# Five moves in one pipeline: where the residual, the gated rows and the ranks of a routed block are computed

## The chip, the core and the metric

The kernel runs on one core of a Trainium2 chip. A core has five engines that run at the same time and meet at semaphores: TensorE (PE, with its weight loads PEld), VectorE (DVE), ScalarE (ACT), GpSimd (POOL) and SyncE (SP), which only issues DMAs here. Each engine takes its own instructions strictly in the order in which they are written. The metric is the time of one execution on the device in microseconds.

## The reference

The block has 16 batches of 256 tokens of 128 numbers. Cut to what matters:

```python
h = layernorm(x) * (1 + ca) + sa                  # sa, ca, ga, sb, cb, gb from silu(c) @ wmod
q, k = relu(h @ Wq.T) / scale, relu(h @ Wk.T) / scale     # 16 heads of 8
v, u = h @ Wv.T, silu(h @ Wu.T)
o = q @ (k.T @ v)                                 # per batch and head, no softmax
x = x + ga * ((norm_of_each_head(o) * u) @ Wo.T)  # residual
h = layernorm(x) * (1 + cb) + sb
expert, weight = argmax and max of softmax(h @ gate_w)    # 8 experts, one per token
x = x + gb * weight * (gelu(h @ w1[expert] + b1[expert]) @ w2[expert] + b2[expert])
```

The kernel computes the expert only for its own tokens: each token's row is scattered into a table in DRAM, region by region of the experts, and the table is then read back in tiles of 128 rows.

## The kernel before

**Turns.** The 16 batches go through a software pipeline of nine steps (0 to 8). Turn i does step s for batch i - s, so that a full turn works on nine batches at once; there are 24 turns (0 to 23), turns 8 to 15 are a loop of four turns run twice, and from turn 20 on the first expert tiles are mixed in. `Turn` gives the batch, `b(step)`, and the buffer, `slot(step)`. The order within a turn is written out by hand for each engine, in a function `turn(t)` of each engine's block; nothing reorders it. The steps are:

- step 0: statistics of x (DVE). Step 1: the root that gives one over the standard deviation.
- step 2: `xn` (ACT), its transposes (PE), `hT` (ACT), the products for k, v, u in `kvu_ps` and for q in `qT_ps` (PE).
- step 3: k, v, q and tanh of u are taken from PSUM (ACT, L589 to L592), `silu_u` (DVE, L804), k times v (PE, L1102), `kv_sb` (DVE), the product with q (PE, L1155), its square `sq` and its copy `att_sb` (ACT).
- step 4: the sums of squares per head go into the root; `gain` is silu times the root (POOL, L488), `gated` is `att_sb` times `gain` (DVE, L901), and two transposes of it (PE, L1176).
- step 5: `gatedT` (ACT, L596), then PE adds x (a product with the identity, L1113) and the projection (L1116) in PSUM, `x2_sb` (ACT, L623) and its statistics (DVE).
- step 6 and 7: the root again, `xn2` (ACT), transposes, `h2T` (ACT), logits (PE, L1170); POOL copies x2, the gate and the token number into `rows`.
- step 8: the best expert as a one-hot row (DVE), ranks within the batch (PE, L1142 to L1146), `place` and the count so far in `next_row` (DVE, L862 to L870), `row_no`, and two scatters (POOL, L523).

**The root.** One chain of eight dependent DVE instructions (links 0 to 7, `root(link)`) serves three batches of a turn: the statistics of step 1 and 6 and the 32 head norms of step 4. Its last link writes `inv`. Other DVE work stands between the links; `silu_u` stands between links 2 and 3. From `inv` and the means DVE makes `shift` (L889), which ACT's `xn` of the next turn needs. POOL's `gain` waits for the same turn's `inv`.

**The same step in the next turn.** What PE transposes in step 4 at the end of a turn, ACT takes as `gatedT` in step 5, in the next turn.

**Behind the turns** 39 expert tiles run, three buffers deep: rows are loaded by SP, transposed, multiplied, put through Gelu, multiplied again and scattered to the output.

In these lines stands the order that the change touches most, ACT's and DVE's around `tanh_u` and `inv`:

```python
nc.scalar.activation(tanh_u[...], kvu_ps[:, :, 2 * D:3 * D], ACT.Tanh, scale=0.5).then_inc(tanh_done, 1)   # L592
...
sc.wait_ge(gatedT_ready, b + 1)                                                                            # step 5
nc.scalar.activation(gatedT[...], gatedT_ps, ACT.Copy).then_inc(gatedT_done, 1)                            # L596
```

Of the kernel before, what the change touches and what calls it, by code (L numbers as in the profile page):

```python
# [27 lines left out]
P = 128  # L28
# [16 lines left out]
RING = 4  # L45
# [18 lines left out]
PLAN_LATE = ((1, 2), (3, 4), (5,), (6,))  # L64
GROUP = 4
# [38 lines left out]
LAPS = (BATCHES - FILL + RING - 1) // RING  # L104


def at(t, turn):

    return t.loop is None and t.first == turn


def turns(eng, body, first=0):

    for i in range(first, FILL):
        body(Turn(i))
    with eng.Fori(0, LAPS) as lap:
        for r in range(RING):
            body(Turn(FILL + r, lap))
    for i in range(FILL + RING * LAPS, BATCHES + STEPS):
        body(Turn(i))  # L120


def adaln_block(nc, x, Wq, Wk, Wv, Wu, Wo, gate_w, w1, b1, w2, b2, c, wmod, out):
# [4 lines left out]
    with ctx:  # L128
# [61 lines left out]
        qT = sb("qT", [P, PAIR, SEQ])  # L190
        k_sb = sb("k_sb", [P, PAIR, T, D])
# [10 lines left out]
        x2_sb = sb("x2_sb", [P, RING, T, D])  # L202
# [5 lines left out]
        onehot = sb("onehot", [P, RING, T, EXPERTS], BF16)  # L208
# [12 lines left out]
        rows = sb("rows", [P, RING, T, ROW])  # L221
# [82 lines left out]
        x2_put = sem("x2_put")  # L304
# [5 lines left out]
        place_step, row_no_done = sem("place_step"), sem("row_no_done")  # L310
        scattered = [sem(f"scattered{s}") for s in range(RING)]
# [19 lines left out]
        def _(sp):  # L331
# [61 lines left out]
            for s in range(RING):  # L393
                sp.wait_ge(scattered[s], 16 * (T * (BATCHES // RING) + 1))
# [12 lines left out]
        def _(pool):  # L407
# [35 lines left out]

            nc.gpsimd.memset(b2_rows[:, :], 0.0).then_inc(b2_step, 1)
# [37 lines left out]
            def turn(t):  # L482
                if t.live(4):
# [6 lines left out]
                        inv[:, t.slot(0), HEAD_LO:NRM].unsqueeze(2).to_broadcast([P, T * HEADS, HD]), ALU.mult).then_inc(gain_done, 1)  # L490
                if at(t, ZERO_TURN):
# [4 lines left out]
                if t.live(7):  # L496

                    b, s = t.b(7), t.slot(7)
                    if isinstance(b, int) and b == 0:
                        for slot in range(RING):  # L500
                            pool.wait_ge(scattered[slot], 16)
                    if not (isinstance(b, int) and b < RING):
                        pool.wait_ge(scattered[s], 16 * (T * t.lap(7) + 1))
                    nc.gpsimd.tensor_copy(rows[:, s, :, ROW_TOK:ROW_TOK + 1].rearrange("p t o -> p (t o)"),
                                          token_no[:, bass.ds(b, 1), :].rearrange("p o t -> p (o t)")).then_inc(token_put, 1)
                    if isinstance(b, int) and b == 0:
                        pool.wait_ge(gate2_spread[0], 16)
                    if t.loop is not None and t.first == FILL:
                        for g in range(1, GROUPS):
                            pool.wait_ge(gate2_spread[g], 16)  # L510
                    wait_apart(pool, x2_done, b + 1, pool_passed)
# [731 lines left out]
```

## Time and profile before

| | us |
|---|---|
| median of 3 runs (205.04 to 206.65) | 206.0 |
| the profiled execution | 206.41 |
| its span, first to last instruction | 204.7 |
| PE busy in the span | 174.6 (85%) |
| DVE busy | 146.3 (72%) |
| ACT busy | 141.3 (69%) |
| POOL busy | 109.6 (54%) |

The busy share is a mean over two stages. Up to about 106 us the turns run, from there to 130 us the last turns and the first tiles overlap, and from 134 to 192 us the expert tiles follow each other at about 2 us each. The granted clock of TensorE is 1.00 of full speed but for 3.4 us around 107 us and for the end, where it is 0.50. In a timeline a row gives the start and the length of an instruction; if its engine was idle before it, the length of that and what ended it stand in brackets. Instructions of one engine overlap by some tens of nanoseconds, so the step from one start to the next tells more than a length.

### The profile page before, as it was taken

Reading aid. Unit: us, or ns where it says so; the run is one execution under the profiler, and the core shown is the slowest. Engines: PE = TensorE matmul, PEld = TensorE weight load, DVE = VectorE, ACT = ScalarE, POOL = GpSimd, SP = SyncE. Lnnn points to the kernel's source line nnn. Section 1 sums busy time; section 2 is a strip of 40 time slices with the busy share of each in tenths; the row PEclk is TensorE's granted clock in tenths of the full one; section 3 lists DMA queues with packets and bytes.
Section 4 is the critical chain, followed back from the end, with each engine's and each line's share of the span. In section 5 each row is a group of like instructions: output and inputs, shape, how many; then the busy total and the mean of one; then the engine's idle time right before and its main releaser. Section 6 shows DMA issues by size and latency. Waiting matters only on the chain.

```text
span 204.7 us, 6233 instructions
## 1 busy us (share of the span) xinstructions
PE 174.6 (85%) x1313; PEld 148.7 (73%) x1314; DVE 146.3 (72%) x813; ACT 141.3 (69%) x461; POOL 109.6 (54%) x172
## 2 busy tenths in 40 slices
PE   0878888899999999999676889999999999999800
PEld 0644556677777777777566679799999999999700
DVE  1785799989999999899977889665646546556310
ACT  2235756899999999998687846566676766767400
POOL 8212383337665666665874667654635445445430
PEclk9999999999999999999978999999999999999975
DMA  5618487305555455522783233277666454200000
GB/s 161 192 42 225 148 290 141 88 2 182 183 180 179 142 180 180 181 81 95 245 263 100 77 116 111 74 188 196 187 173 170 140 144 115 68 25 30 15 0 0
DMA packets 22297, 27.17 MB, mean 133 GB/s; under 512 B 2727, under 2 KB 18737, under 8 KB 22272
## 3 DMA queue, kind: packets, MB, share of 16 engines
q1 hardware_dynamic: 18240, 16.75, 30.1%
q0 software_dynamic: 3744, 10.01, 13.7%
q8 instruction: 9, 0.15, 0.3%
q14 instruction: 16, 0.13, 0.3%
q10 hardware_dynamic: 288, 0.13, 0.2%
HBM read 16.85 MB, written 10.48 MB: 134 GB/s over the span
## 4 chain that ended last, share of the span: by engine, by line
PE 41%; DVE 21%; ACT 17%; issue 9%; DMA 4%; POOL 2%; DVEq 1%; SPq 1%; ACTq 0%; POOLq 0%
PE ps L1073 14%; PE ps L1085 13%; ACT xn L583 3%; PE ps L1125 3%; ACT hT L600 2%; ACT h2T L627 2%; DMA wmod_sb<-in_L_wmod_dram 2%; ACT xn L605 2%; PE ps L1059 2%; DVE err L740 2%; ACT k_sb L589 1%; PE ps L1116 1%; ACT v_sb L590 1%; DVE gated L901 1%; PE ps L1102 1%
## 5 line engine op out<-in xcount | busy, mean ns | idle before, releaser
L565 ACT ACTIVATE actT<-ps,b1T 128x128 f32<-128x128 f32 x156 | 44.7, 367 | 26.3 <-PE ps L1073 25.4
L478 POOL DMA_INDIRECT out_dram<-res,dst_no x39 | 38.7, 991 | 33.7 <-DVE res L979 23.3
L1073 PE MATMUL ps<-tT,w_tile 128*128 128x128 f32 x312 | 43.3, 281 | 0.3 <-DVE w_tile L966 0.3
L1085 PE MATMUL ps<-w_sb,actT 128*128 x312 | 41.9, 277 | 1.1 <-DVE scaled L976 0.7
L523 POOL DMA_INDIRECT row_table<-rows,row_no x32 | 32.3, 1009 | 19.7 <-POOL rows L513 9.0
L1085 PEld LDWEIGHTS ps<-w_sb,actT 128*128 128x128 f32 x312 | 37.9, 192 | 2.5 <-issue 2.4
L1073 PEld LDWEIGHTS ps<-tT,w_tile 128*128 128x128 f32 x312 | 39.3, 196 | 0.5 <-issue 0.4
L966 DVE COPY w_tile<-w_sb 128x512 f32 x36 | 15.5, 431 | 19.3 <-PE ps L1073 12.3
L488 POOL TENSOR_TENSOR gain<-silu_u,inv 128x256 f32<-128x256 f32 x16 | 10.0, 626 | 23.4 <-DVE inv L752 23.4
L583 ACT ACTIVATE xn<-x_sb,shift,inv 128x128 f32<-128x128 f32 (+1 forms) x32 | 14.0, 488 | 2.9 <-DVE shift L889 2.7
L1125 PE MATMUL ps<-wkvuT,hT 128*128 128x384 f32 x32 | 14.2, 528 | 1.5 <-ACT hT L600 1.3
L605 ACT ACTIVATE xn<-x_sb,shift,inv 128x128 f32<-128x128 f32 x32 | 14.4, 516 | 0.0
L1161 PE MATMUL ps<-wkvuT,hT 128*128 128x384 f32 x32 | 13.6, 509 | 0.0
L974 DVE TENSOR_TENSOR dst_no<-got,skip 128x1 uint32<-128x1 f32 x39 | 6.2, 160 | 10.2 <-PE ps L1087 6.0
L976 DVE SCALAR_TENSOR_TENSOR scaled<-ps,got 128x128 f32<-128x128 f32 x39 | 13.4, 343 | 0.0
L979 DVE TENSOR_TENSOR res<-scaled,got 128x128 f32<-128x128 f32 x39 | 11.6, 297 | 1.3
L1102 PE MATMUL ps<-v_sb,k_sb 128*128 128x128 f32 x64 | 11.1, 296 | 1.3 <-ACT v_sb L590 0.5
L558 ACT ACTIVATE tT<-ps 128x128 f32<-128x128 f32 x39 | 11.3, 290 | 1.2 <-PE ps L1059 1.2
L1170 PEld LDWEIGHTS ps<-ident_gate,h2T 128*128 128x128 f32 x64 | 9.6, 193 | 3.6 <-ACT h2T L627 0.7
L1102 PEld LDWEIGHTS ps<-v_sb,k_sb 128*128 128x128 f32 x64 | 8.3, 190 | 4.6 <-ACT v_sb L590 3.9
L1155 PE MATMUL ps<-kv_sb,qT 128*128 128x128 f32 x64 | 10.8, 291 | 0.8 <-DVE kv_sb L826 0.7
L1059 PE MATMUL ps<-ident_gate,got 128*128 128x128 f32 x39 | 11.0, 281 | 0.5 <-DMA got<-row_table 0.4
(184 smaller groups left out, 419.4 us busy)
## 6 DMA issues: line engine op xcount, KB each, us to landing
got<-row_table SPq DMA_DIRECT2D x39, 193.0 KB, 2.7
w_sb<-in_L_ffn_w_dram SPq DMA_DIRECT2D x16, 256.0 KB
row_table<-got POOLq DMA_DIRECT2D x4, 386.0 KB, 3.7
gateB<-mod_rows SPq DMA_DIRECT2D x4, 256.0 KB, 5.2
x_sb<-in_L_attn_x_dram SPq DMA_DIRECT2D x1, 1024.0 KB, 8.4
gate2B<-mod_rows SPq DMA_DIRECT2D x4, 256.0 KB, 5.1
out_dram<-res,dst_no POOLq DMA_INDIRECT x39
x_sb<-in_L_attn_x_dram SPq DMA_DIRECT2D x1, 512.0 KB, 4.8
```

What stands on the lines that cost most here:

```text
L478: nc.gpsimd.indirect_dma_start(out=out_rows, out_offset=bass.IndirectOffsetOnAxis(ap=dst_no[:, s:s + 1], axis=0), in_=res[:, s, :], in_off ...
L523: nc.gpsimd.indirect_dma_start(out=table, out_offset=bass.IndirectOffsetOnAxis(ap=row_no[:, s, n:n + 1], axis=0), in_=rows[:, s, n, :].bit ...
L565: last = nc.scalar.activation(actT[:, s, ch * P:(ch + 1) * P], hid_ps[:, k % PAIR, ch * P:(ch + 1) * P], ACT.Gelu, bias=b1T[:, bass.ds(e * ...
L583: nc.scalar.activation(xn[:, s % PAIR, n, :], x_sb[:, bass.ds(b, 1), n, :].rearrange("p o d -> p (o d)"), ACT.Identity, scale=inv[:, ip, L ...
L605: nc.scalar.activation(xn2[:, s % PAIR, n, :], x2_sb[:, s, n, :], ACT.Identity, scale=inv[:, ip, LN2_LO + n:LN2_LO + n + 1], bias=shift[:, ...
L966: nc.vector.tensor_copy(w1_tile[:, s, :], w1_sb[:, bass.ds(e * FF, FF)]).then_inc(w1_done, 1)
L1059: nc.tensor.transpose(tT_ps, got[:, k, ROW_H:ROW_H + D], ident[:, :]).then_inc(tT_ready, 1)
L1073: last = nc.tensor.matmul(hid_ps[:, k % PAIR, ch * P:(ch + 1) * P], w1_tile[:, s, ch * P:(ch + 1) * P], tT[:, s, :], start=True, stop=True)
L1085: nc.tensor.matmul(y, actT[:, s, ch * P:(ch + 1) * P], w2_sb[:, bass.ds(e * FF + ch * D, D)], start=(ch == 0), stop=False)
L1102: last = nc.tensor.matmul(kv_ps, k_sb[:, s % PAIR, n, :], v_sb[:, s % PAIR, n, :], start=(n == 0), stop=(n == T - 1))
L1125: nc.tensor.matmul(kvu_ps[:, 0, :], hT[:, s % PAIR, 0:P], wkvuT[:, :], start=True, stop=True)
L1161: nc.tensor.matmul(kvu_ps[:, 1, :], hT[:, s % PAIR, P:2 * P], wkvuT[:, :], start=True, stop=True).then_inc(kvu_ready, 1)
```

## The change

The work is the same; five things move.

- **gated** goes from DVE to POOL, behind `gain`, with a wait on `gain` itself, and **gatedT** on ACT stands ahead of what is taken from `kvu_ps`.
- **Residual**: PE no longer adds x in PSUM and ACT no longer copies the sum. DVE adds `proj_ps` and `x_sb` right into `rows`, between `kv_sb` and link 5 of the root; `proj_ps` has two halves. POOL's copy of x2 goes. The projection stands ahead of k times v on PE.
- **Ranks**: each partition keeps a tally of the tokens that it has sent to each expert, a 128x8 reduction on DVE per batch (it starts at the expert's region). Three matmuls with it give the whole row number in PSUM, so that `place` and the addition to `next_row` go; `next_row` is written only where a plan is made.
- **shift** stands right behind `inv`.
- **k and q** are taken from PSUM by one Relu of 128x512.

`rows` and `row_no` have eight buffers instead of four, and the loop of turns is written out flat.

```diff
@@ POOL, step 4
+                    pool.wait_ge(gain_done, b + 1)
+                    pool.wait_ge(att_done, b + 1)
+                    nc.gpsimd.tensor_tensor(gated[:, s % PAIR, :, :].rearrange("p t d -> p (t d)"), att_sb[:, s % PAIR, :],
+                                            gain[:, s % PAIR, :, :].rearrange("p h k -> p (h k)"), ALU.mult).then_inc(gated_done, 1)
@@ POOL, step 7
-                    nc.gpsimd.tensor_copy(rows[:, s, :, ROW_X:ROW_X + D], x2_sb[:, s, :, :]).then_inc(x2_put, 1)
@@ ACT
-                    nc.scalar.activation(k_sb[:, s % PAIR, :, :], kvu_ps[:, :, 0:D], ACT.Relu).then_inc(k_done, 1)
-                    nc.scalar.activation(v_sb[:, s % PAIR, :, :], kvu_ps[:, :, D:2 * D], ACT.Copy).then_inc(v_done, 1)
-                    nc.scalar.activation(qT[:, s % PAIR, :].rearrange("p (n k) -> p n k", n=T), qT_ps, ACT.Relu).then_inc(qT_done, 1)
-                    nc.scalar.activation(tanh_u[:, s % PAIR, :, :], kvu_ps[:, :, 2 * D:3 * D], ACT.Tanh, scale=0.5).then_inc(tanh_done, 1)
                 if t.live(5):
                     b, s = t.b(5), t.slot(5)
                     sc.wait_ge(gatedT_ready, b + 1)
                     nc.scalar.activation(gatedT[:, s % PAIR, :], gatedT_ps, ACT.Copy).then_inc(gatedT_done, 1)
+                if t.live(3):
+                    b, s = t.b(3), t.slot(3)
+                    sc.wait_ge(kvu_ready, b + 1)
+                    nc.scalar.activation(kq_sb[:, s % PAIR, :, :, :], kq_ps, ACT.Relu).then_inc(kq_done, 1)
+                    nc.scalar.activation(v_sb[:, s % PAIR, :, :], kvu_ps[:, :, D:2 * D], ACT.Copy).then_inc(v_done, 1)
+                    nc.scalar.activation(tanh_u[:, s % PAIR, :, :], kvu_ps[:, :, 2 * D:3 * D], ACT.Tanh, scale=0.5).then_inc(tanh_done, 1)
...
-                    nc.scalar.activation(x2_sb[:, s, :, :].rearrange("p t d -> p (t d)"), proj_ps, ACT.Copy).then_inc(x2_done, 1)
@@ DVE
+                if t.live(8):
+                    dve.wait_ge(onehot_done, b8 + 1)
+                    dve.wait_ge(tally_done, b8 + 1)
...
+                        nc.vector.tensor_reduce(tally[:, b8 + 1, 0, :], tally[:, b8, :, :].rearrange("p n e -> p e n"), AX.X, ALU.add).then_inc(tally_done, 1)
                 if t.live(3):
 
                     dve.wait_ge(kv_ready, b3 + 1)
                     nc.vector.tensor_tensor(kv_sb[:, s3 % PAIR, :], kv_ps, head_mask[:, :], ALU.mult).then_inc(kv_done, 1)
+                if t.live(5):
...
+                    dve.wait_ge(proj_ready, b5 + 1)
+                    nc.vector.tensor_tensor(rows[:, b5 % ROWS, :, ROW_X:ROW_X + D],
+                                            proj_ps[:, b5 % PAIR, :].rearrange("p (t d) -> p t d", t=T), x_sb[:, b5, :, :], ALU.add).then_inc(x2_done, 1)
                 root(5)
...
                 root(7)
+                if rooted:
+                    dve.wait_ge(root_step, ROOT_LINKS * i)
+                    nc.vector.scalar_tensor_tensor(out=shift[:, ti, :], in0=mean_var[:, ti, :, 0], scalar=-1.0, in1=inv[:, ti, 0:2 * T],
+                                                   op0=ALU.mult, op1=ALU.mult).then_inc(shift_done, 1)
...
-                    nc.vector.tensor_tensor(place[:, :, :], rank_ps, next_row[:, :].unsqueeze(1).to_broadcast([P, T, EXPERTS]),
-                                            ALU.add).then_inc(place_step, 1)
...
+                    nc.vector.tensor_tensor(place1[:, :, :], rank_ps, tally[:, b8, 1:1 + T, :], ALU.mult).then_inc(place_done, 1)
...
-                    nc.vector.tensor_tensor(next_row[:, :], next_row[:, :], total_ps, ALU.add).then_inc(place_step, 1)
@@ PE, step 5, now ahead of step 3
-                    nc.tensor.matmul(proj_ps, ident[:, :], x_sb[:, bass.ds(b, 1), :, :].rearrange("p o t d -> p (o t d)"), start=True, stop=False)
...
+                    for n in range(T):
+                        last = nc.tensor.matmul(proj_ps[:, b % PAIR, n * D:(n + 1) * D], gatedT[:, s % PAIR, n * P:(n + 1) * P],
+                                                wo_gate[:, b, :], start=True, stop=True)
@@ PE, step 8
+                    nc.tensor.matmul(rank_ps, before[:, :], tally[:, b, 1:1 + T, :], start=True, stop=False)
+                    nc.tensor.matmul(rank_ps, ones[:, :], tally[:, b, 0:1, :].to_broadcast([P, T, EXPERTS]), start=False, stop=False)
+                    nc.tensor.matmul(rank_ps[:, 1, :], ones[:, :], tally[:, b, 1, :], start=False, stop=True).then_inc(rank_ready, 1)
```

The order on ACT in one full turn, from `xn` (step 2) to `hT`, before (`ISA` and `REGISTER_ALU` set registers of the loop):

```order
L583 ACTIVATE xn<-x_sb,shift,inv 128x128
L589 ACTIVATE k_sb<-ps 128x256
L590 ACTIVATE v_sb<-ps 128x256
L591 ACTIVATE qT<-ps 128x256
L592 ACTIVATE tanh_u<-ps 128x256
L595 REGISTER_ALU
L596 ACTIVATE gatedT<-ps 128x256
L600 ISA
L600 ACTIVATE hT<-ps,modT 128x256
```

and now:

```order
L573 ACTIVATE xn<-x_sb,shift,inv 128x128 x2
L579 ACTIVATE gatedT<-ps 128x256
L583 ACTIVATE kq_sb<-ps 128x512
L584 ACTIVATE v_sb<-ps 128x256
L585 ACTIVATE tanh_u<-ps 128x256
L589 ACTIVATE hT<-ps,modT 128x256
```

`gatedT` moved from behind `tanh_u` to right behind `xn`, and k and q are one instruction.

On DVE the piece of a full turn from the one-hot row of step 8 to `row_no`, now:

```order
L800 TENSOR_TENSOR tally<-score,best 128x16
L810 TENSOR_REDUCE tally<-tally 128x8
L814 TENSOR_TENSOR kv_sb<-ps,head_mask 128x128
L820 TENSOR_TENSOR rows<-ps,x_sb 128x2x128
L729 SCALAR_TENSOR_TENSOR err<-err,nrm 128x36
L828 BN_AGGR mean_var<-st 128x2 x2
L731 SCALAR_TENSOR_TENSOR err<-err 128x36
L840 TENSOR_REDUCE psum_w<-probs 128x2
L733 SCALAR_TENSOR_TENSOR inv<-err,guess 128x36
L844 SCALAR_TENSOR_TENSOR shift<-mean_var,inv 128x4
L862 TENSOR_TENSOR place<-ps,tally 128x16
```

The tally and the residual (`rows<-ps,x_sb`) came in ahead of `inv`, and `shift` stands right behind it, where `place`, `place1`, the addition to `next_row`, one of the statistics and a reciprocal stood between the two.

On POOL one full turn, now:

```order
L483 TENSOR_TENSOR gain<-silu_u,inv 128x256
L488 TENSOR_TENSOR gated<-att_sb,gain 128x256
L498 COPY rows<-token_no 128x2
L502 COPY rows<-gate2B 128x2x128
L513 DMA row_table<-rows,row_no 32768x386 x2
```

`gated` is new between `gain` and the copies, and the copy of x2 is gone.

## Rows read from the trace of the kernel before

**Rows 1.** Busy us of each engine in a full turn; the columns are named in its first line.

```profile
core 0: us, PE busy (x) PEld busy (x) DVE busy (x) ACT busy (x) POOL busy (x), PEclk, DMA share, GB/s
72.94:78.14 5.20, 5.14 (x38) 4.08 (x37) 4.91 (x36) 5.16 (x17) 3.42 (x7) 1.00 0.57 177
```

**Rows 2.** Timeline of that turn: start us, us, engine, line, operation, out<-in [idle before <-releaser].

```profile
72.94 0.88 ACT L583 ACTIVATE xn<-x_sb,shift,inv 128x128 f32 x2
...
73.73 0.36 ACT L589 ACTIVATE k_sb<-ps 128x256 f32<-128x256 f32 x1
...
74.52 0.39 ACT L592 ACTIVATE tanh_u<-ps 128x256 f32<-128x256 f32 x1
...
74.78 0.40 ACT L596 ACTIVATE gatedT<-ps 128x256 f32<-128x256 f32 x1
...
74.94 0.42 DVE L804 SCALAR_TENSOR_TENSOR silu_u<-tanh_u,ps 128x256 f32<-128x256 f32 x1
...
75.04 0.59 ACT L600 ACTIVATE hT<-ps,modT 128x256 f32<-128x256 f32 x1
...
76.62 0.20 DVE L752 SCALAR_TENSOR_TENSOR inv<-err,guess 128x36 f32<-128x36 f32 x1
...
76.91 0.62 POOL L488 TENSOR_TENSOR gain<-silu_u,inv 128x256 f32<-128x256 f32 x1 [0.61 <-DVE inv L752]
...
77.82 0.19 DVE L889 SCALAR_TENSOR_TENSOR shift<-mean_var,inv 128x4 f32<-128x4 f32 x1
...
78.14 0.88 ACT L583 ACTIVATE xn<-x_sb,shift,inv 128x128 f32 x2
...
78.21 0.41 DVE L901 TENSOR_TENSOR gated<-att_sb,gain 128x256 f32<-128x256 f32 x1
```

**Rows 3.** Timeline of DVE, silu_u and inv in turns 8, 17 and 18.

```profile
43.26 0.42 DVE L804 SCALAR_TENSOR_TENSOR silu_u<-tanh_u,ps 128x256 f32<-128x256 f32 x1 [0.26 <-ACT tanh_u L592]
...
44.82 0.20 DVE L752 SCALAR_TENSOR_TENSOR inv<-err,guess 128x36 f32<-128x36 f32 x1
...
90.68 0.41 DVE L804 SCALAR_TENSOR_TENSOR silu_u<-tanh_u,ps 128x256 f32<-128x256 f32 x1
...
92.68 0.19 DVE L752 SCALAR_TENSOR_TENSOR inv<-err,guess 128x36 f32<-128x36 f32 x1
...
96.11 0.41 DVE L804 SCALAR_TENSOR_TENSOR silu_u<-tanh_u,ps 128x256 f32<-128x256 f32 x1
...
97.56 0.20 DVE L752 SCALAR_TENSOR_TENSOR inv<-err,guess 128x36 f32<-128x36 f32 x1
```

**Rows 4.** Groups by form: busy us, mean ns | idle before, releaser; three DVE operations.

```profile
L804 DVE SCALAR_TENSOR_TENSOR silu_u<-tanh_u,ps 128x256 f32<-128x256 f32 x16 | 6.7, 418 | 3.3 <-ACT tanh_u L592 3.2
...
L862 DVE TENSOR_TENSOR place<-ps,ends 128x16 f32<-128x16 f32 x16 | 2.7, 171 | 2.7 <-PE ps L1146 2.6
...
L870 DVE TENSOR_TENSOR ends<-ends,ps 128x8 f32<-128x8 f32 x16 | 2.4, 151 | 0.0
```

**Rows 5.** Timeline of DVE and ACT in turn 7, gated held up, then gatedT.

```profile
35.54 1.47 DVE L901 TENSOR_TENSOR gated<-att_sb,gain 128x256 f32<-128x256 f32 x1 [0.34 <-POOL gain L488]
...
37.54 0.38 ACT L596 ACTIVATE gatedT<-ps 128x256 f32<-128x256 f32 x1
```

**Rows 6.** Timeline of ACT, gatedT in turns 8, 16 and 19.

```profile
42.89 0.42 ACT L596 ACTIVATE gatedT<-ps 128x256 f32<-128x256 f32 x1
...
85.16 0.42 ACT L596 ACTIVATE gatedT<-ps 128x256 f32<-128x256 f32 x1
...
99.87 0.38 ACT L596 ACTIVATE gatedT<-ps 128x256 f32<-128x256 f32 x1 [1.16 <-PE ps L1176]
```

**Rows 7.** Timeline of PE in the turn of group 2.

```profile
75.86 0.81 PE L1125 MATMUL ps<-wkvuT,hT 128*128 128x384 f32 x2
...
78.94 0.38 PE L1176 MATMUL ps<-ident_gate,gated 128*128 128x128 f32 x2
```

**Rows 8.** Timeline of POOL and DVE in turn 19.

```profile
102.09 0.64 POOL L488 TENSOR_TENSOR gain<-silu_u,inv 128x256 f32<-128x256 f32 x1
...
102.35 0.41 DVE L889 SCALAR_TENSOR_TENSOR shift<-mean_var,inv 128x4 f32<-128x4 f32 x1
```

More of the change, by code:

```diff
@@ L64 @@
 PLAN_LATE = ((1, 2), (3, 4), (5,), (6,))
+ROWS = 8
 GROUP = 4
@@ L76, with __init__ @@
 class Turn:
-    def __init__(self, first, loop=None):
-        self.first, self.loop = first, loop
+    def __init__(self, first):
+        self.first = first
     def live(self, step):
-        return self.loop is not None or 0 <= self.first - step < BATCHES
+        return 0 <= self.first - step < BATCHES
     def b(self, step):
-        at = self.first - step
-        return at if self.loop is None else self.loop * RING + at
+        return self.first - step
     def slot(self, step):
@@ L92, in lap @@
     def lap(self, step):
-        at = (self.first - step) // RING
-        return at if self.loop is None else self.loop + at
+        return (self.first - step) // RING
 def wait_apart(eng, signal, value, passed):
@@ L103 @@
 FILL = STEPS
-LAPS = (BATCHES - FILL + RING - 1) // RING
 def at(t, turn):
-    return t.loop is None and t.first == turn
+    return t.first == turn
 def turns(eng, body, first=0):
[L114 to L119, printed above, removed]
+    for i in range(first, BATCHES + STEPS):
         body(Turn(i))
@@ L375, in turn @@
                 if t.live(6):
-                    if t.loop is not None:
+                    if STEPS <= t.first < STEPS + EXPERTS:
                         load_expert(t.b(8))
@@ L496, in turn @@
                 if t.live(7):
[L498 to L511, printed above, removed]
-                    nc.gpsimd.tensor_copy(rows[:, s, :, ROW_X:ROW_X + D], x2_sb[:, s, :, :]).then_inc(x2_put, 1)
-                    nc.gpsimd.tensor_copy(rows[:, s, :, ROW_G:ROW_G + D],
-                                          gate2B[:, bass.ds(b, 1), :].to_broadcast([P, T, D])).then_inc(token_put, 1)
+                    b = t.b(7)
@@ L610, in turn @@
                     sc.wait_ge(logit_d_done, b + 1)
-                    if t.loop is None and t.first >= TILE_TURN:
+                    if t.first >= TILE_TURN:
                         nc.scalar.activation(probs[:, s, :, :], logit_d[:, s, :, :], ACT.Tanh, scale=0.5).then_inc(probs_done, 1)
@@ L724, in turn @@
                 bits = lambda ap: ap.bitcast(I32)
-                by_tanh = t.loop is None and t.first >= TILE_TURN
+                by_tanh = t.first >= TILE_TURN
                 exps_before = 3 * (t.first - TILE_TURN)
```

150 lines of the change are left out of this document (69 added, 81 removed).

## The prediction, made before the changed kernel ran

> **What bounds the kernel now.** I read the engines' busy time by stretch first, then the timeline of one turn, then the same two instructions in other turns, then the start of one ScalarE copy from turn to turn. In a full turn (one step of the software pipeline, all nine steps live) PE is busy 5.14 us, DVE 4.91 us and ACT 5.16 us of 5.20 us [rows 1]. No single engine can be named from that. Three engines that are all nearly full, with POOL at 3.42 us, look more like a loop that runs through them than like one full queue, so I followed one turn round the loop.
>
> In the timeline [rows 2] `inv` (the last link of the root) ends at 76.82. DVE then works through place, statistics and reciprocal and writes `shift` at 77.82 to 78.01, ACT starts `xn` on it at 78.14, and in the turn shown it came to `k_sb` 0.79 us after `xn`, to `tanh_u` another 0.79 us later (three copies at 0.26 us), and DVE to `silu_u` 0.42 us after that. From `silu_u` to the end of the next `inv` is 1.88 us. The sum is 1.32 + 0.79 + 0.79 + 0.42 + 1.88 = 5.20 us, the turn from `xn` at 72.94 to `xn` at 78.14. So the turn is one loop: **inv, shift, xn, tanh, silu, inv**. A part of the change that is not on this loop, or does not make a longer one, will not move the turn. `gatedT` stands behind `tanh_u` on ACT and so outside the loop: it is ready long before ACT comes to it.
>
> **The change, part by part.**
>
> *Early shift.* `shift` now follows `inv` at once, so the 1.00 us between the end of `inv` (76.82) and the start of `shift` (77.82) leaves the old loop [rows 2].
>
> *gatedT ahead of k, v, tanh on ACT; gated on POOL.* This is the part that decides. The second input of `gatedT` of a turn is `gated` of the turn before, which POOL makes behind `gain`, and `gain` waits for that turn's `inv`. Before, `gatedT` came after `tanh_u`, so a late one delayed `tanh_u` of the turn after only. Now everything behind it waits: `kq_sb`, `v_sb`, `tanh_u`, and on DVE `silu_u`, and behind that the links of the root and `inv`, and behind those `gain` and `gated` of the same turn. That is a loop that closes in one turn. Its length:
> - `gatedT` to `silu_u`: 0.26 (75.04 less 74.78), 0.79 for k, q and v, 0.42 from `tanh_u` to `silu_u` [rows 2]: 1.47 us. The merged Relu of k and q handles as many elements as the two did, and I take it at their price. If it cost as little as one of them (0.26) the loop would be 0.26 us shorter; it can hardly cost more than two, so nothing is added on the other side.
> - `silu_u` to the end of `inv`: 1.76 us where the trace shows least waiting (43.26 to 45.02) [rows 3], plus the residual and the tally that now stand in between. The residual reads PSUM and SBUF and writes 128x256, as `silu_u` does at 0.418 us; the tally is a small reduction, like place and ends at 0.171 and 0.151 us [rows 4]. With 0.42 and 0.17: 2.35 us. From below, the two could hide 0.1 us in gaps between the links; from above, the tally reads what the instruction ahead of it has just written and may stand for another 0.1 us.
> - end of `inv` to the end of `gain`: 76.82 to 77.53, 0.71 us [rows 2].
> - `gated` on POOL: 0.62 us, the price of `gain` (same engine, same operation, same size) [rows 2]. The ends are 0.41 us, what DVE takes for it [rows 2], and 1.47 us, what it took on DVE when held up [rows 5]; `gain` is by far the nearest row.
> - end of `gated` to `gatedT`, through the two transposes on PE: 37.01 to 37.54, 0.53 us [rows 5].
>
> Together 1.47 + 2.35 + 0.71 + 0.62 + 0.53 = **5.68 us**.
>
> At the price of `gated` a rule speaks against the change. The rows have 0.41 us on DVE and 0.62 us on POOL, a factor of 1.5. The Trainium skill (GPSIMD Engine Reference, Engine selection) gives elementwise work on a tile to VectorE and has GPSIMD about twice as slow with two inputs. By the page the estimate for `gated` would be 0.82 us, a turn 5.88 us and the end 2.2 us later than in the sum below; the sum takes 0.62.
>
> *Which turns.* From turn 8 to 16 `gatedT` starts at 42.89 and at 85.16: eight turns of 5.28 us [rows 6]. At 5.68 they are 8 x 0.40 = 3.2 us longer. Turns 16 and 18 have no statistics of x: `silu_u` to `inv` is 1.65 us [rows 3], the loop 1.47 + 1.65 + 0.59 + 1.86 = 5.57 us. Turn 17 also holds the early plan: 2.19 us [rows 3], the loop 6.11 us. These three take 14.71 us now (85.16 to 99.87) [rows 6] and would take 17.25, 2.5 us longer. In turns 5 to 7 the tally and place are missing, the residual is there, and POOL still multiplies the weights by the gate; there the loop is about as long as the turn is now, and I count nothing.
>
> *Whole ranks.* Place (0.171) and ends (0.151) go, the tally (0.17) comes [rows 4]: 0.15 us of DVE in a turn. In turns 8 to 18 that is inside or beside the loop above. In turns 19 to 23, which have no tanh, DVE is the long queue, and five turns give back 0.8 us. The ends are nothing and 1.5 us (the drain's own waits may cover it; shorter queues on ACT and POOL may add to it).
>
> *Residual by VectorE.* On ACT one copy of 0.26 us goes; ACT has waits to spare once the loop is longer, so it is counted at nothing, and the same holds for PE, which loses the multiplication by the identity and two small matmuls. The new wait on DVE for the projection has the links of the root queued behind it. The projection follows `gatedT` by its own end and a handful of matmuls, about 1.2 us, while DVE comes there some 2.5 us after `gatedT`; nothing waits. If `gatedT` had stayed behind `tanh_u`, that cover would be gone.
>
> *Projection ahead of k times v, eight row buffers, flat turns, PSUM in two halves.* k times v waits for `v_sb` anyway, which ends after `gatedT`. Behind the longer POOL stretch stand the copies into the row and the two scatters: POOL trades a copy for a multiplication and stays far below the turn at 3.42 us busy [rows 1]. No wait for a free row buffer ends on the path in the rows, so more of them are worth nothing. Nothing in SP's queue moves.
>
> **Sum.** 3.2 + 2.5 - 0.8 = +4.9 us. The profiled execution took 206.41 us (span 204.7 us and 1.7 us around it), which gives 211.3; it stands 0.4 us above the median of 206.0, so against the median 210.9, rounded to **211.0 us**. The expert tiles after it run on PE alone and only start later.
>
> **The rivals.**
>
> *Faster: the new loop does not hold.* If `gatedT` were in time at its new place, the old loop would be a microsecond shorter, and ACT would be the bound: 5.16 us busy less 0.26 [rows 1, 2], 4.9 us, 0.3 us less in each of eleven turns, and 0.8 us from the drain: 206.0 - 4.1, about 202. For it: POOL has room, and three engines lose work. It decides at `gain` and `gated` together taking under about 0.6 us behind `inv` instead of 1.33; no row has that. Against it also stands a second loop, through PE: `gatedT`, k and q, v, tanh, `hT` (1.31 us to its start, 0.59 us long) [rows 2], then PE from the next matmul to the end of the transposes of `gated`, 75.86 to 79.32 [rows 7], 3.46 us, less 0.05 for two small matmuls. That is 5.3 us with no time for handing over. Chance 0.10.
>
> *About the same: only the loop through PE closes.* If `gated` overlaps with `gain` or is as quick as on DVE and the merged Relu saves its 0.26, the turn is the 5.3 to 5.4 us of the PE loop, 0.1 us over today's, and the three late turns lose 1 us: with the drain's 0.8 the end is at 206 to 208, say 207. Chance 0.13.
>
> *Slower still: shift loses the race for the port.* In turn 19 `gain` started at 102.09 and `shift`, issued at 102.35, took 0.41 us instead of 0.19 and ended with `gain` [rows 8]. The early `shift` reads two SBUF tensors and starts a few hundredths ahead of `gain`. The Trainium skill (GPSIMD Engine Reference, Key points) says that GPSIMD shares its SBUF interfaces with VectorE, with contention for instructions with two SBUF inputs; the row agrees. If `shift` were held through both POOL multiplications it would end 1.38 us behind `inv`, `xn` start 0.13 us and `gatedT` 0.92 us later, at 2.30 instead of 1.86 us behind `inv`. Eleven turns of 0.44 us make 4.8 us: 216. It decides when DVE's wait for its own link ends later than POOL's. Chance 0.07.
>
> **Numbers.** The forecast has 0.70. A difference under about 1% (206.0 plus or minus 2.1) is what a measurement of this kernel can't tell from none. Faster by over 1% is the first rival, 0.10. Within 1% is the second rival, 0.13. Slower has the rest, 0.77. The range runs from 206.8, which takes in most of the second rival and the lower ends of the merged Relu and the drain, to 214.0, which takes in `gated` at the page's price and some waiting of DVE; the first and third rival are left out.
>
> **What would show it.** In the changed kernel's turns 8 to 15 `gatedT` should start every 5.7 us, ACT should sit idle ahead of it for half a microsecond or more with the transposes of `gated` as releaser, and DVE ahead of `silu_u` with `tanh_u` as releaser. POOL should show `gated` some 0.6 us long right behind `gain`, and `shift` should stand at once behind `inv` at under 0.2 us. ACT, DVE and PE should all be less busy than now. The prediction is wrong if `gatedT` follows `xn` without a gap, if the turn is under 5.3 us, or if the turns are longer and the end isn't.

## The result, and the profile after

The changed kernel took **216.4 us** (median of 5 runs, 215.68 to 219.29), the kernel before 206.0 us in the same series; the ratio is 1.052, with an interval of 1.048 to 1.057. The ratio, here and below, leaves out runs more than 1.5% above the quickest of their kernel (here 219.29) and so is not quite that of the medians. The sign was forecast, the size was not: 211.0 us and a range up to 214.0. The profiled execution of the changed kernel took 218.42 us (span 216.7), 2.0 us above its median, so the two traces lie 12.0 us apart and the medians 10.4.

First the turn that answers to [rows 1], in the view of busy times by stretch, and below it two stretches for the clock:

```profile
core 0: us, PE busy (x) PEld busy (x) DVE busy (x) ACT busy (x) POOL busy (x), PEclk, DMA share, GB/s
62.43:68.31 5.88, 5.35 (x35) 3.88 (x33) 4.98 (x34) 5.00 (x15) 3.82 (x6) 1.00 0.53 164
...
103.75:109.52 5.77, 3.52 (x23) 2.67 (x23) 4.86 (x32) 3.78 (x12) 3.84 (x6) 1.00 0.71 198
109.95:120.19 10.24, 8.44 (x38) 7.29 (x38) 7.33 (x48) 7.30 (x19) 6.16 (x11) 0.50 0.70 193
```

The turn is 5.88 us. DVE and ACT now stand still for 0.9 us of it, where [rows 1] left them 0.29 and 0.04: a loop sets the turn. Its timeline, as in [rows 2]:

```profile
62.43 0.38 ACT L579 ACTIVATE gatedT<-ps 128x256 f32<-128x256 f32 x1 [0.69 <-PE ps L1162]
...
62.71 0.59 ACT L583 ACTIVATE kq_sb<-ps 128x512 f32<-128x512 f32 x1
...
63.45 0.40 ACT L585 ACTIVATE tanh_u<-ps 128x256 f32<-128x256 f32 x1
...
63.89 0.42 DVE L787 SCALAR_TENSOR_TENSOR silu_u<-tanh_u,ps 128x256 f32<-128x256 f32 x1 [0.72 <-ACT tanh_u L585]
...
64.91 0.18 DVE L810 TENSOR_REDUCE tally<-tally 128x8 bf16<-128x24 bf16 x1
...
65.21 0.42 DVE L820 TENSOR_TENSOR rows<-ps,x_sb 128x256 f32<-128x256 f32 x1
...
66.00 0.20 DVE L733 SCALAR_TENSOR_TENSOR inv<-err,guess 128x36 f32<-128x36 f32 x1
...
66.23 0.16 DVE L844 SCALAR_TENSOR_TENSOR shift<-mean_var,inv 128x4 f32<-128x4 f32 x1
...
66.35 0.63 POOL L483 TENSOR_TENSOR gain<-silu_u,inv 128x256 f32<-128x256 f32 x1 [1.51 <-DVE inv L733]
...
67.05 0.73 POOL L488 TENSOR_TENSOR gated<-att_sb,gain 128x256 f32<-128x256 f32 x1
...
67.09 0.63 PE L1156 MATMUL ps<-ident_gate,h2T 128*128 128x136 f32 x4
...
67.83 0.44 PE L1162 MATMUL ps<-ident_gate,gated 128*128 128x128 f32 x2
...
68.31 0.38 ACT L579 ACTIVATE gatedT<-ps 128x256 f32<-128x256 f32 x1 [0.69 <-PE ps L1162]
```

ACT waits 0.69 us ahead of `gatedT` for the transposes of `gated`, DVE 0.72 us ahead of `silu_u` for `tanh_u`, POOL 1.51 us ahead of `gain` for `inv`. The four pieces are `gatedT` to `silu_u` 1.46, `silu_u` to the end of `inv` (66.20) 2.31, from there to the end of `gated` (67.78) 1.58, and 0.53 to the next `gatedT`: 5.88 us. `gatedT` in turns 8, 16 and 19, as in [rows 6]:

```profile
44.80 0.38 ACT L579 ACTIVATE gatedT<-ps 128x256 f32<-128x256 f32 x1 [0.46 <-PE ps L1162]
...
91.81 0.39 ACT L579 ACTIVATE gatedT<-ps 128x256 f32<-128x256 f32 x1 [0.69 <-PE ps L1162]
...
109.52 0.38 ACT L579 ACTIVATE gatedT<-ps 128x256 f32<-128x256 f32 x1 [1.54 <-PE ps L1162]
```

Eight turns are 47.01 us (before 42.27), the three after them 17.71 (before 14.71). Against [rows 4], by form on DVE (mean ns after the bar's busy time): the two additions, to `place` and to the ends, are gone and the tally costs the 0.17 us forecast for it; the residual costs what `silu_u` costs. The `place` row that is left is `place1` (a view leaves out such numbers), which was there before as a product of two SBUF tiles at 0.305 us on average.

```profile
L820 DVE TENSOR_TENSOR rows<-ps,x_sb 128x256 f32<-128x256 f32 x16 | 6.7, 417 | 2.0 <-PE ps L1091 2.0
...
L844 DVE SCALAR_TENSOR_TENSOR shift<-mean_var,inv 128x4 f32<-128x4 f32 x21 | 3.4, 162 | 0.7
...
L810 DVE TENSOR_REDUCE tally<-tally 128x8 bf16<-128x24 bf16 x16 | 2.9, 179 | 0.5
...
L862 DVE TENSOR_TENSOR place<-ps,tally 128x16 f32<-128x16 f32 x16 | 2.7, 168 | 0.0
```

### The profile page after: what moved, and what is told of

Read it like the earlier page. It is cut to its first block, busy times and chain, and to the rows that moved or that the text cites. A ratio compares the mean times of both kernels' runs of the same rounds, so it can differ in the third digit from the quotient of the medians.

```text
span 216.7 us, 5692 instructions
## 1 busy us (share of the span) xinstructions
PE 179.5 (83%) x1251; PEld 149.4 (69%) x1252; DVE 147.0 (68%) x798; ACT 137.7 (64%) x429; POOL 115.4 (53%) x173
## 4 chain that ended last, share of the span: by engine, by line
PE 44%; DVE 23%; ACT 10%; POOL 6%; DMA 5%; issue 5%; SPq 2%; DVEq 1%; POOLq 0%; ACTq 0%
PE ps L1057 13%; PE ps L1069 12%; POOL gated L488 4%; PE ps L1162 3%; ACT kq_sb L583 3%; PE ps L1108 3%; ACT gatedT L579 3%; DVE silu_u L787 2%; DVE rows L820 2%; PE ps L1147 2%; DMA out_dram<-res,dst_no 2%; ACT v_sb L584 2%; DMA b_in<-in_L_ffn_b_dram 2%; PE ps L1043 2%; PE ps L1091 2%
## 5 line engine op out<-in xcount | busy, mean ns | idle before, releaser
L1108 PE MATMUL ps<-wkvuT,hT 128*128 128x384 f32 x32 | 16.2, 593 | 1.6 <-ACT hT L589 0.7
L1091 PE MATMUL ps<-wo_gate,gatedT 128*128 128x128 f32 x64 | 12.0, 314 | 6.4 <-ACT gatedT L579 6.4
L1091 PEld LDWEIGHTS ps<-wo_gate,gatedT 128*128 128x128 f32 x64 | 9.2, 206 | 9.9 <-issue 8.9
L787 DVE SCALAR_TENSOR_TENSOR silu_u<-tanh_u,ps 128x256 f32<-128x256 f32 x16 | 6.7, 421 | 12.8 <-ACT tanh_u L585 12.8
L594 ACT ACTIVATE xn<-rows,shift,inv 128x128 f32<-128x128 f32 x32 | 14.3, 511 | 0.0
L1147 PE MATMUL ps<-wkvuT,hT 128*128 128x384 f32 x32 | 14.1, 524 | 0.0
L579 ACT ACTIVATE gatedT<-ps 128x256 f32<-128x256 f32 x16 | 6.1, 384 | 11.5 <-PE ps L1162 11.5
L1100 PE MATMUL ps<-v_sb,kq_sb 128*128 128x128 f32 x64 | 11.9, 311 | 1.3 <-ACT v_sb L584 1.3
L1156 PEld LDWEIGHTS ps<-ident_gate,h2T 128*128 128x128 f32 x64 | 10.3, 208 | 3.6 <-ACT h2T L608 0.7
```

What stands on the lines that cost most here:

```text
L594: nc.scalar.activation(xn2[:, s % PAIR, n, :], rows[:, b % ROWS, n, ROW_X:ROW_X + D], ACT.Identity, scale=inv[:, ip, LN2_LO + n:LN2_LO + n ...
L1091: last = nc.tensor.matmul(proj_ps[:, b % PAIR, n * D:(n + 1) * D], gatedT[:, s % PAIR, n * P:(n + 1) * P], wo_gate[:, b, :], start=True, s ...
L1108: nc.tensor.matmul(kvu_ps[:, 0, :], hT[:, s % PAIR, 0:P], wkvuT[:, :], start=True, stop=True)
L1147: nc.tensor.matmul(kvu_ps[:, 1, :], hT[:, s % PAIR, P:2 * P], wkvuT[:, :], start=True, stop=True).then_inc(kvu_ready, 1)
```

## Experiments

The theory: the time lies in the loop that the early `gatedT` closes, and in TensorE's granted clock, which fell to half in turn 6 and again behind turn 18. The rivals: GpSimd, which now does both multiplications (its time, or its port), or VectorE's residual and tally, wherever `gatedT` stands. In the table, times are medians (those of the kernel before lay between 205.7 and 206.4 in the series beside them, and a ratio is to its own series); turns are read off the starts of `gatedT` in each profiled run; "at half" is how long the granted clock stood at half between its first rise and the stretch at the very end. The diffs are shortened to the order of the instructions.

| kernel | us | ratio to before (interval) | turn, 8 to 16 | turns 16 to 19 | at half |
|---|---|---|---|---|---|
| before | 206.0 | | 5.28 | 14.71 | 3.4 |
| after | 216.4 | 1.052 (1.048 to 1.057) | 5.88 | 17.71 | 13.7 |
| e1 gatedT and k times v back | 206.9 | 1.001 (0.997 to 1.005) | 5.07 | 15.26 | 10.2 |
| e2 before, gatedT early | 215.2 | 1.046 (1.041 to 1.050) | 5.93 | 17.34 | 3.4 |
| e3 product first | 218.5 | 1.059 (1.054 to 1.064) | 6.09 | 17.79 | 10.2 |
| e4 PE kept busy | 213.3 | 1.035 (1.031 to 1.039) | 5.87 | 17.78 | 3.4 |
| e5 gatedT back alone | 211.8 | 1.031 (1.024 to 1.038) | 5.51 | 15.97 | 6.8 |
| e6 residual late | 212.1 | 1.030 (1.023 to 1.036) | 5.54 | 17.17 | 10.2 |
| e7 e1, PE busy | 204.5 | 0.993 (0.990 to 0.995) | 5.07 | 15.47 | 0 |
| e8 e7, residual late | 204.5 | 0.991 (0.988 to 0.995) | 5.07 | 15.62 | 0 |
| e9 e1, product first | 208.6 | 1.011 (1.004 to 1.018) | 5.26 | 16.20 | 10.2 |
| e10 e1, PE busy in fewer places | 204.3 | 0.991 (0.987 to 0.994) | 5.07 | 15.24 | 0 |
| e11 e10, residual late | 204.3 | 0.990 (0.985 to 0.995) | 5.07 | 15.08 | 0 |

**e1: the order of ACT and PE as before, all else as after.**

```diff
 # ACT
-if t.live(5): gatedT <- gatedT_ps
 if t.live(3): kq_sb, v_sb, tanh_u
+if t.live(5): gatedT <- gatedT_ps
 # PE
+if t.live(3): k times v
 if t.live(5): projection
-if t.live(3): k times v
```

> The loop theory: the new time is the loop from ACT's gatedT copy through Relu, v, tanh, silu, the root chain, GpSimd's gain and gated and the two transposes back to gatedT. With gatedT behind tanh again (and k times v ahead of the projection again) the silu no longer waits for it; a turn falls from 5.88 us to 5.1 to 5.3 us, the 4.7 us of turns 8 to 16 and the 3.0 us of turns 16 to 19 go, and with them part of the stretches at half clock: 204 to 209 us. Rival, GpSimd itself: gated on GpSimd (0.73 us against 0.41) or the residual and the tally on VectorE cost the time wherever gatedT stands: 214 to 217 us.

206.9 us. GpSimd still does both multiplications, VectorE the residual and the tally, and nothing of the 10.4 us is left: the rival falls. In its timeline ACT comes to `gatedT` without a wait, and `gated` has been ready since 71.84:

```profile
70.29 0.16 DVE L844 SCALAR_TENSOR_TENSOR shift<-mean_var,inv 128x4 f32<-128x4 f32 x1
...
70.81 0.38 ACT L614 ACTIVATE att_sb<-ps 128x256 f32<-128x256 f32 x1
...
71.07 0.88 ACT L573 ACTIVATE xn<-x_sb,shift,inv 128x128 f32<-128x128 f32 x2
...
71.11 0.73 POOL L488 TENSOR_TENSOR gated<-att_sb,gain 128x256 f32<-128x256 f32 x1
...
71.84 0.59 ACT L579 ACTIVATE kq_sb<-ps 128x512 f32<-128x512 f32 x1
71.89 0.20 PEld L1162 LDWEIGHTS ps<-ident_gate,gated 128*128 128x128 f32 x2
71.89 0.44 PE L1162 MATMUL ps<-ident_gate,gated 128*128 128x128 f32 x2
...
72.84 0.41 ACT L585 ACTIVATE gatedT<-ps 128x256 f32<-128x256 f32 x1
```

The turn is 5.07 us, 0.21 less than before, and yet the whole is no faster: its clock stood at half for 10.2 us. So the loop is not what takes the clock down there; e7 returns to that.

```profile
98.37:108.61 10.24, 8.12 (x37) 7.25 (x38) 7.64 (x51) 7.29 (x19) 6.28 (x10) 0.50 0.76 217
```

**e2: the kernel before, with `gatedT` ahead of k alone.**

```diff
 # ACT
+if t.live(5): gatedT <- gatedT_ps
 if t.live(3): k_sb, v_sb, qT, tanh_u
-if t.live(5): gatedT <- gatedT_ps
```

> The kernel before with one part of the change alone: ACT copies gatedT ahead of k, v, q and tanh. The loop theory: gated is still VectorE's and quick, but the loop closes in one turn: 1.47 us from gatedT to silu with the q copy's 0.26 us still ahead of tanh on top, about 1.8 us from silu to the end of inv, some 1.8 us from there to gated, 0.5 us to the next gatedT: 5.6 to 5.8 us a turn for 5.2; 210 to 214 us. Rival, GpSimd itself: the order on ACT costs nothing by itself: 205 to 207 us.

215.2 us, 1.2 over the range expected: this one move costs 9.6 us (the kernel before took 205.7 beside it) without any other part of the change. Its clock stood at half in turn 6 (3.4 us from 32.99), as in the kernel after, and not at all behind turn 18. It also shows what `gated` on GpSimd is worth. On VectorE it starts 0.67 us after the end of `gain` (65.31 and 0.63), behind other work of that queue, and ends 1.79 us after `inv` (65.23), against 1.58 on GpSimd:

```profile
65.03 0.20 DVE L752 SCALAR_TENSOR_TENSOR inv<-err,guess 128x36 f32<-128x36 f32 x1
...
65.31 0.63 POOL L488 TENSOR_TENSOR gain<-silu_u,inv 128x256 f32<-128x256 f32 x1 [1.11 <-DVE inv L752]
...
66.61 0.41 DVE L901 TENSOR_TENSOR gated<-att_sb,gain 128x256 f32<-128x256 f32 x1
```

**e3: the other order of the two multiplications.**

```diff
 # POOL
-wait silu, inv;  gain  <- silu_u * inv
-wait gain, att;  gated <- att_sb * gain
+wait silu, att;  gain  <- att_sb * silu_u
+wait gain, inv;  gated <- gain * inv
```

> The kernel after, but GpSimd multiplies attention by silu first, which waits for no inv, and by inv second: one of its two multiplications leaves the loop, and their sum stays. The loop theory: inv's end to gated's end falls from 1.58 us to about 0.85 us, the turn from 5.88 us to 5.2 to 5.4 us (PE's own turn then binds), 11 turns: 209 to 212.5 us. Rival, GpSimd's busy time or its port, which stay as they are: 215 to 217.5 us.

218.5 us: the expectation fell, 2 us to the wrong side. One turn of it, from `gatedT` at 67.21 to 73.34:

```profile
68.67 0.42 DVE L787 SCALAR_TENSOR_TENSOR silu_u<-tanh_u,ps 128x256 f32<-128x256 f32 x1 [0.61 <-ACT tanh_u L585]
...
69.00 0.53 DVE L726 SCALAR_TENSOR_TENSOR guess<-err,guess 128x36 f32<-128x36 f32 x1
...
69.41 0.73 POOL L483 TENSOR_TENSOR gain<-att_sb,silu_u 128x256 f32<-128x256 f32 x1
...
69.73 0.47 DVE L721 TENSOR_TENSOR err<-guess 128x36 f32<-128x36 f32 x1
...
71.41 0.20 DVE L733 SCALAR_TENSOR_TENSOR inv<-err,guess 128x36 f32<-128x36 f32 x1
...
71.75 0.63 POOL L487 TENSOR_TENSOR gated<-gain,inv 128x256 f32<-128x256 f32 x1 [1.61 <-DVE inv L733]
...
72.46 0.63 PE L1156 MATMUL ps<-ident_gate,h2T 128*128 128x136 f32 x4
...
72.92 0.38 PE L1162 MATMUL ps<-ident_gate,gated 128*128 128x128 f32 x2
```

The end of `inv` to the end of `gated` did fall, from 1.58 to 0.77 us. But `silu_u` to the end of `inv` grew from 2.31 to 2.94: two links of the root took 0.53 and 0.47 us (0.19 each in the kernel after), beside the multiplication that now runs there. And `gated`, ready at 72.38, found PE at the logits until 72.92: 0.96 us to the next `gatedT` instead of 0.53. The gain of 0.81 is eaten by 0.63 and 0.43.

**e4: PE kept busy where it waits.**

```diff
 # PE, in turns 5, 6 and from 17 on
+12 matmuls ones x ones, bf16, into columns that gated's transposes overwrite
 wait gated_done
...
+6 of them into the projection's columns
 wait gatedT_done
```

> The kernel after, with matmuls of ones into columns of PSUM that nothing reads yet, put on PE ahead of its wait for gated (12) and for gatedT (6), in turns 5, 6 and 17 to 20, where the granted clock fell to half for 3.4 and 10.2 us. It takes no wait away. The clock theory: the granted clock stays at its full level through these stretches and 2 to 4 us come back: 212 to 214.5 us. Rival: PE at half clock only used up its own idle time: 215.5 to 217 us.

213.3 us, 3.1 less (3.5 by the ratios), as expected, with the same turns from 8 to 19. The view by stretch shows the clock (PEclk):

```profile
34.86:38.27 3.41, 3.34 (x28) 2.52 (x27) 3.19 (x19) 1.42 (x4) 1.68 (x3) 1.00 0.47 141
102.94:108.71 5.77, 4.55 (x45) 3.72 (x43) 4.79 (x32) 3.78 (x12) 3.79 (x6) 1.00 0.67 190
108.71:119.90 11.19, 7.45 (x71) 6.15 (x69) 9.70 (x65) 9.81 (x26) 7.54 (x12) 1.00 0.63 188
119.90:123.31 3.41, 3.41 (x17) 3.41 (x18) 2.61 (x19) 3.07 (x11) 1.42 (x4) 0.50 0.31 116
```

In the kernel after, PE was busy 3.52 of the 5.77 us of turn 18 (103.75 to 109.52) and the granted clock was 0.50 from 109.95 to 120.19, the lower of its two levels, 1.2 GHz; here it was busy 4.55 us of the same turn and kept 1.00, 2.4 GHz, until 119.90. Then it fell for 3.4 us all the same, as long as in the kernel before, so the 13.7 us at half were cut to 3.4, not to nothing.

**e5: `gatedT` back on ACT, the projection still ahead of k times v on PE.** The diff is the ACT half of e1's.

> The kernel after with ACT's gatedT copy alone moved back behind tanh; the projection stays ahead of k times v on PE, which now waits for tanh's successor before it may start k times v. The loop theory: silu is free of gatedT, but k times v, its mask, the attention and its square start about 0.9 us later in each turn: a turn of 5.2 to 5.7 us and 207 to 212 us. Rival, PE's order is free: as with both moved back, 206 to 207.5 us.

211.8 us, turn 5.51: inside the range. ACT's half of e1 gives back 4.6 us and PE's half, on top of it, 4.9. With `gatedT` late, PE waits 0.86 us for it ahead of the projection with k times v queued behind; VectorE then waits 0.35 us for kv, and the attention and its square come later.

**e6: VectorE's tally and residual behind `inv` and `shift`, `gatedT` early as in after.**

```diff
 # DVE
-tally reduce;  (kv_sb);  residual
+(kv_sb)
 ... inv, shift
+tally reduce;  residual
```

> The kernel after with VectorE's tally and residual moved behind inv and shift, gatedT still early on ACT (a projection also waits for the residual of the batch ahead of it, which is done by then). The loop theory: 0.53 us leaves the stretch from silu to the end of inv, the turn falls from 5.88 to 5.3 to 5.4 us, and turns 17 to 19, whose loop runs through the projection and the residual, shrink as well: 208 to 212 us. Rival, the loop is not what the turn costs (GpSimd's two multiplications, or VectorE's 5.0 us of work): 215 to 217.5 us.

PE's projection here also waits for the residual of the batch ahead. 212.1 us, turn 5.54, 0.1 us over the range expected: the loop was hit again, without touching ACT or GpSimd. The stretch from `silu_u` (61.15) to the end of `inv` (62.91) is 1.76 us, 0.55 less than in after. Of these the turn kept 0.34, since `gated` ended at 64.49 but PE stood at the logits until 64.81:

```profile
61.15 0.42 DVE L787 SCALAR_TENSOR_TENSOR silu_u<-tanh_u,ps 128x256 f32<-128x256 f32 x1 [0.67 <-ACT tanh_u L585]
...
62.71 0.20 DVE L733 SCALAR_TENSOR_TENSOR inv<-err,guess 128x36 f32<-128x36 f32 x1
...
63.76 0.73 POOL L488 TENSOR_TENSOR gated<-att_sb,gain 128x256 f32<-128x256 f32 x1
...
64.35 0.63 PE L1156 MATMUL ps<-ident_gate,h2T 128*128 128x136 f32 x4
...
64.81 0.38 PE L1162 MATMUL ps<-ident_gate,gated 128*128 128x128 f32 x2
```

**e7 and e8: e1 with PE kept busy, and then the late residual as well.** The diffs are those of e1, e4 (16 matmuls ahead of `gated` and 8 ahead of `gatedT` in turn 6 and from turn 17 on, 6 ahead of `xn2` from turn 20 on) and e6.

> gatedT behind tanh, k times v ahead of the projection, and PE kept busy ahead of its waits in turn 6 and from turn 17 on (16, 8 and 6 matmuls of ones), which take no wait away. The clock theory: the granted clock does not fall in turns 18 to 20 (it stood at half for 10.2 us with the order alone), and 1.5 to 3 us come back: 203.5 to 205.5 us, just under the kernel before. Rival: the drain is bound elsewhere, 206 to 207 us.

> The same, and VectorE's tally and residual behind inv and shift as well. In turns 8 to 16 VectorE's own work binds a turn (5.07 us with the order alone), which the move does not change; in turns 17 to 19 the residual leaves the loop gatedT, projection, residual, inv, gated, gatedT: 0.5 us in each of three turns: 201.5 to 204 us. Rival: row_no and the scatters, which now come 0.5 us later, bind the turn: 205 to 207 us.

Both 204.5 us. The clock stayed up and 2.4 us came back by the medians, 1.6 by the ratios to the kernel before: of e1's seven runs in its ratio two, at 204.5 and 204.9, were as quick as e7's, with a mean granted clock of 0.966 and 0.968 where the other five had 0.945 to 0.959. Both are below the kernel before by an interval that leaves out no change. The late residual brought nothing: e8's expectation, at most 204, fell. Its turn 16 takes 5.63 us instead of 5.10, which uses up what turns 18 and 19 save.

**e9: e1 with the product first.** The diffs of e1 and e3.

> gatedT behind tanh and k times v ahead of the projection, where VectorE's own 5.07 us bind a turn and no loop does; and GpSimd's product of attention and silu ahead of the one with inv, so that it runs beside VectorE's root chain. The port theory, from the trace with the product first: two of VectorE's instructions there took 0.53 and 0.47 us instead of 0.19 and 0.18 us while GpSimd multiplied; the turn grows by 0.4 to 0.7 us, to 5.5 to 5.8 us: 211 to 216 us. Rival, the longer turn with the product first came from PE's queue (the transposes of gated behind the logits) alone: 5.0 to 5.15 us a turn, 205 to 208 us.

208.6 us, turn 5.26 on average: between the two expectations. A small VectorE instruction beside GpSimd's multiplication is held here too (0.67 us), in a turn in which VectorE waits for no other engine:

```profile
71.36 0.41 DVE L820 TENSOR_TENSOR rows<-ps,x_sb 128x256 f32<-128x256 f32 x1
...
71.56 0.73 POOL L483 TENSOR_TENSOR gain<-att_sb,silu_u 128x256 f32<-128x256 f32 x1
...
71.69 0.67 DVE L729 SCALAR_TENSOR_TENSOR err<-err,nrm 128x36 f32<-128x36 f32 x1
```

**e10 and e11: e7 and e8, with the matmuls of ones only where PE stood idle in e1.**

```diff
-16, 8 and 6 matmuls in turn 6 and from turn 17 on
+14 ahead of gated in turn 18, 6 in turn 19; 8 ahead of gatedT in turns 19, 20; 8 ahead of xn2 in turn 21
```

> gatedT behind tanh, k times v ahead of the projection, and the matmuls of ones only where PE stood idle in that order's trace: 14 ahead of gated in turn 18 (1.23 us idle), 6 in turn 19 (0.38), 8 ahead of gatedT in turns 19 and 20 (0.62 and 0.73) and 8 ahead of xn2 in turn 21 (1.30). In turn 17 the 24 matmuls of the version with more of them stood in the way of work (that turn took 5.76 us instead of 5.09). The clock theory: the clock stays up and 0.5 us more come back: 203 to 204.5 us. Rival: the clock falls again, 205.5 to 207 us.

> The same, with VectorE's tally and residual behind inv and shift: with fewer matmuls of ones the turns 16 and 17 should lose the 0.6 us that they had each over 5.07 us, and turns 18 and 19 stay at 4.2 and 4.7 us: 202.5 to 204 us. Rival: the drain behind turn 20 takes the gain up, 204 to 205 us.

Both 204.3 us, with the clock up as in e7 and e8; the half microsecond that fewer of them should free can't be told from nothing (204.5 for e7). e11's expectation, 202.5 to 204, fell: turn 17 did shrink to 4.95 us, but turn 16 again took 5.63. The plainest of the four, e10, beats both kernels: 0.991 of the time before (0.987 to 0.994) and 12 us under the change.

## Why the prediction was right and wrong

The mechanism was the one forecast, and the waits that the prediction named are in the trace. The sum was mis-sized by a factor of two, in three steps: the turn by 0.20 us (2.0 us in all), turns 5 to 7 at nothing (0.7), and the clock, not priced (3.1, the largest). Below, where `gatedT` starts (and the end) is compared with the kernel before; e4 is the changed kernel with the clock held up but for 3.4 us from 119.90 on. The first row is the start, where `gatedT` of turn 5 came between 24.7 and 27.1 us in all the kernels; it is not explained.

| stretch | forecast, us | after | e4 |
|---|---|---|---|
| start to turn 5 | 0 | +0.5 | +0.4 |
| turns 5 to 8 | 0 | +1.4 | +0.7 |
| turns 8 to 16 | +3.2 | +4.7 | +4.7 |
| turns 16 to 19 | +2.5 | +3.0 | +3.1 |
| turn 19 to the end | -0.8 | +2.4 | -1.1 |
| sum (profiled runs) | +4.9 | +12.0 | +7.7 |

- *The loop, too short by 0.20 us a turn.* 5.88 instead of 5.68. Right to 0.05: `gatedT` to `silu_u` (1.46 for 1.47, the merged Relu at the price of two), `silu_u` to the end of `inv` (2.31 for 2.35), the transposes (0.53). **Wrong was the end of `inv` to the end of `gated`: 1.58 for 1.33.** `gain` starts 0.15 us after `inv` instead of 0.09; GpSimd waits another 0.08 us for its own `gain`, which the sum left out; and `gated` takes 0.73 instead of 0.62. The prediction took the price of `gain` since it was the nearest row. The two differ in one operand: `gain` reads `inv` broadcast, 32 values in a partition, `gated` reads two full tiles; in e3, where the operands are exchanged, so are the times, 0.73 and 0.63. The 0.20 us of the turn made 1.5 us in turns 8 to 16 and 0.5 in the three after them.
- *The page's price.* `gated` took 0.73 us on GpSimd and 0.41 on VectorE [rows 2], a factor of 1.8. The Trainium skill (GPSIMD Engine Reference, Engine selection) has GPSIMD about twice as slow with two inputs, and the trace agrees. That its estimate of a 5.88 us turn came true to the digit is luck, with 0.09 us too much for `gated` in place of waits that the sum lacked.
- *Turns 5 to 7, counted at nothing: wrong.* The loop held there too, +0.7 us in e4 with the clock up: ACT waited for the transposes of `gated` ahead of each of the `gatedT` from turn 5 to 8 (0.42, 1.00, 0.72 and 0.45 us there). In the kernel after, 3.4 us at half clock in turn 6 made it 1.4; e2 and e6, with the same wait of about 1 us in turn 6, had them too, and e1 and e5, without it, had not.
- *The clock, not priced: wrong.* 216.4 less 213.3 is 3.1 us. The prediction had PE less busy among its own signs, counted PE's lost work at nothing, and put no price on the clock. One wait in which the slow PE shows is the residual's, which was to wait for nothing: in turns 19 and 20 VectorE waited 0.68 and 1.27 us for the projection, in e4 0.10 and 0.78. The 10.2 us at half behind turn 18 do not come from the loop alone: e1, without it, has them too, and e2, with the loop and no other part of the change, has none there. Which other part of the change takes the clock down was not separated.
- *The drain, -0.8 us for the ranks: not shown.* From turn 19 to the end e4 gave back 1.1 us at the same 3.4 us of half clock as the kernel before, near the forecast. But among the runs without half clock in this stretch e2, with the old ranks, took 105.2 us, and e7, e8, e10 and e11, with the new, 104.8 to 106.0: no gain. What the stretch goes with is the clock: 107.7 and 107.8 with 6.8 us at half (e6, e5), 108.7 to 109.9 with 10.2 us (e1, after, e3), where only e9 lies lower, at 106.9.
- *The projection ahead of k times v, at nothing: it fits, but no run moved it alone with `gatedT` early.* There `v_sb` ends after `gatedT`, and the projection does not hold k times v up; with `gatedT` late it costs 0.44 us a turn (e5 against e1). The residual on VectorE, which was to lose its cover then, waited for nothing in turns 5 to 18 of e1 and e5.
- *The early shift.* It opened the old loop, as the first rival said: in e1 `shift` ends at 70.45 and ACT comes to `xn` only at 71.07, behind `att_sb`. What sets the 5.07 us there, where that rival had ACT at 4.9, is VectorE's queue: DVE is busy 4.88 us of a turn and waits only for its own results, ACT is busy 4.87 and waits 0.15 us for PE.
- *The rivals.* The third rival's 216 us came close, but not by its mechanism: `shift` took 0.162 us on average, started 0.12 us ahead of `gain` and was not held. Its port does hold VectorE elsewhere (e3, e9). The loop through PE, 5.3 us, showed in e3 and e6, as PE's logits ahead of the transposes of `gated`.

Not settled: why the late residual costs turn 16 half a microsecond (e8, e11), what takes the clock down behind turn 18 in some of these kernels, and the spread of the runs: 215.7 to 219.3 in five runs of the changed kernel, 204.9 to 207.8 in all those of the kernel before beside the experiments.

## What to carry to other kernels

When an instruction is moved up in an in-order queue, ask whether its input comes from the turn before by way of what stands behind it: then a slack edge becomes a loop that closes in one turn, and every hand-over on it (here 0.15 us to GpSimd, 0.08 us for its own result) counts each turn. Price an operation by a row with the same operands, not only the same size. And read the granted clock of the stretch behind a change as well as the waits in it: here 10.2 us at half took up what e1's shorter turns had saved, and 44 small matmuls gave it back.

## What the runs showed of the hardware

- Matmuls of ones into columns nobody reads yet, 44 in e10, kept the granted clock at its upper level in e7 and e10 (in e4 but for 3.4 us). By the medians they were worth 2.4 to 3.1 us, by the ratios 1.6 to 3.5.
- The clock fell at 109.95 in the kernel after though PE had never stood still for more than 1.18 us from the start of turn 17 on.
- VectorE's small instructions with both inputs in SBUF were held by a GpSimd multiplication beside them: 0.67 us instead of 0.19, ending 0.07 us after it (72.36 and 72.29, e9), while one with an input in PSUM that ran beside it kept its 0.41. The Trainium skill (SBUF — State Buffer, Who interferes with whom) says that a VectorE instruction with two SBUF inputs contends with a GpSimd instruction that reads SBUF, and that the order of issue decides who blocks; e9, where GpSimd's started 0.13 us ahead, agrees. In e3 the first of the two held links was issued 0.4 us ahead of the multiplication by the rows and ended 0.12 us after its start, so when that hold began stays open.
